# A four-layer graph network on one core: the weighted sum moves one step nearer to the weighing

## The chip, the core and the metric

The kernel runs on one core of a Trainium2 chip. TensorE (PE), VectorE (DVE), ScalarE (ACT) and GpSimd (POOL) work side by side. Each has its own instruction stream and waits only on semaphores. SyncE (SP) issues most plain transfers, and GpSimd issues the indirect ones. The metric is the device time of one execution in microseconds, as the median of several runs: 4893.64 us before the change.

## The reference

There are 50,000 nodes with 256 features, 25,000 random edges and one self-loop for each node. Four layers run one after the other, and each adds its result to x and normalises the sum:

```
x = layernorm(x + L0(x))   # neighbour sum, 256->512->256, batch normalisation
x = layernorm(x + L1(x))   # two attention layers (4 heads, 1 head), a layernorm and relu between
x = layernorm(x + L2(x))   # attention, 4 heads, relu
x = layernorm(x + L3(x))   # attention, 4 heads
# attention: h = x @ W; e = leaky_relu(es[src] + ed[dst]); w = exp(e - max);
# out = sum over neighbours of w / sum(w) * h[src] + b
```

## The kernel before

The nodes are sorted, padded and cut into 49 groups of 1024 rows (128 partitions by NB = 8 rows). 26 groups hold nodes that have no edge but their own loop: they are called iso here, and attention is a plain product for them. 23 groups hold connected nodes: they are called con. Each con group has one to six **levels**, which is how many neighbour rows each of its nodes needs: sixteen groups have one level, five have two, one has three and the last (group 22) has six.

A first part (to about 1630 us) builds neighbour lists and runs the first layer's two products. It isn't touched. The second part, from L952 on, is a pipeline. A **unit** is one group in one of five passes (t = 0 to 4). t = 0 applies batch normalisation, t = 1 and 2 are the two attentions of the second layer, and t = 3 and 4 are those of the third and the fourth. `schedule` (L56) writes out the order of the 245 units, with 14 empty places among them, as a list of 259 **steps**. A con unit of pass t+1 can start only when all con groups of pass t have been stored, so each pass needs iso units around it. The con groups of a pass come in the order of `orders[t]`: 0 to 10, 21 down to 11, and the six-level group 22 last; in the last pass it is 0 to 10 and then 22 down to 11.

Every engine walks the same list, and does the stages of different units in its step s (L955):
- DVE `weigh(unit s)`: adds the attention terms of the group's own rows and of its gathered rows, and takes the maximum (L1233 to L1244). Only con units with t > 0 have this and the exponential.
- ACT `exponentials(unit s)` (L1413), last in ACT's step.
- DVE `value` and `spread` of unit s-2 (`TO_SUM`): multiplies and adds the own and the gathered rows and the residual (L1258 to L1339), then row statistics (L1350 to L1357). `shift` of unit s-3 (L1365) ends DVE's step.
- ACT `scale` of unit s-3 (L1420, L1422), first in ACT's step.
- ACT `normalise` of unit s-4 (L1439), four pairs of rows.
- PE product of unit s-5 (transposes L1505, matmuls L1516 and L1528). ACT copies the transposed pairs out (L1450, L1453), and then the results: four pairs of rows for con (L1461), two halves for iso in t = 0 and 3 (L1465). `product` in ACT's stream mixes normalise and these copies in a loop of j = 0 to 5. An iso result of t = 1 or 2 is taken by DVE's `take` at s-6 (L1377, L1379), the first thing in DVE's step.
- SP stores the rows, and loads own rows into five buffers (`load_steps`) and residuals into two; POOL gathers the neighbour rows, eight indirect transfers for each level (L1127), into six buffers (`gather_steps`), and in the last pass it scatters the normalised rows to the output, eight transfers for each unit (L1138 con, L1142 iso).

A gather of a level waits until the level six before it has been summed. A six-level unit needs all six buffers at once.

In the prediction "c3.7" is the con unit of group 7 in pass 3, and "i4.12" the iso unit of group 12 in pass 4.

Of the kernel before, what the change touches and what calls it, by code (L numbers as in the profile page):

```python
# [50 lines left out]
def has_residual(v):  # L51

    return v.t == 0 or (v.con and v.t > 1)


def schedule(CON, ISO, n_levels, FLY, LAG, OWN=4):  # L56

    orders = {t: list(range(11)) + list(range(CON - 2, 10, -1)) + [CON - 1] for t in range(4)}  # L60
    orders[4] = list(range(11)) + list(range(CON - 1, 10, -1))
    between = 8
    total = 5 * ISO
    share = (total - 4 * between - 4 * (sum(n_levels) - CON)) / (5 * CON)

    turn = [(0, b, 0) for b in range(FLY)]
    spaced = []

    def next_iso():
        n = len(spaced)  # L70
        ready = [(at, b) for b, (t, g, at) in enumerate(turn) if g < ISO and at <= n]
        if not ready:
            return None
        b = min(ready)[1]
        t, g, _ = turn[b]
        turn[b] = (t + 1, g, n + LAG) if t < 4 else (0, g + FLY, n + LAG)
        return Unit(False, t, g)

    used, due = 0, 0.0
    for t in range(5):  # L80
        for g in orders[t]:

            due += (2 if t == 4 else 0.75) * share + (n_levels[g] - 1 if t else 0)
            while used < int(due):
                v = next_iso()
                if v is None and t and n_levels[g] == 1:
                    break
                used += v is not None
                spaced.append(v)
            spaced.append(Unit(True, t, g))  # L90
        if t < 4:
            for _ in range(between):
                v = next_iso()
                used += v is not None
                spaced.append(v)
            due += between
    while used < total:
        v = next_iso()
        used += v is not None
        spaced.append(v)  # L100
    i = k = r = w = job = pair = slot = row_pair = 0
    iso_slots = {True: 0, False: 0}
    holds = [None] * OWN
    loads, kept, moved = [0] * OWN, [0] * OWN, {}
    for s, v in enumerate(spaced):
        if v is None:
            continue
        v.s, v.i, v.pair, v.slot = s, i, pair, slot
        i += 1
        if v.con:  # L110
            v.k, v.b = k, k % OWN
            v.before, holds[v.b] = holds[v.b], v
            loads[v.b] += 1
            v.loads = loads[v.b]
            k += 1
            if v.t in (0, 2, 3):
                kept[v.b] += 1
                v.kept = kept[v.b]
            if v.t > 0:
                v.w, v.job, v.levels = w, job, n_levels[v.g]  # L120
                w += 1
                job += v.levels
            if v.t < 4:
                v.row_pair = row_pair
                row_pair += 4
                slot += 4
        else:
            if v.t < 4:
                v.iso_slot = iso_slots[v.t in (0, 3)]
                iso_slots[v.t in (0, 3)] += 2  # L130
                slot += 2
        if has_residual(v):
            v.r = r
            r += 1
        if v.t == 4:

            chain = (v.con, v.b if v.con else v.g % FLY)
            moved[chain] = moved.get(chain, 0) + 128
            v.moved = moved[chain]
        if v.t < 4:  # L140
            pair += 4
    return spaced
# [80 lines left out]
def fast_path(nc, ctx, a, out, n_nodes, n_loops, flag):  # L223
# [6 lines left out]
    CON = G - ISO  # L230
# [56 lines left out]
    def at_least(e, name, n):  # L287
        if n > 0:
            e.wait_ge(sem(name), n + (goes_on[name][1] if name in goes_on else 0))

    def done(ins, name):
        ins.then_inc(sem(name), 1)
# [26 lines left out]
    with whole:  # L319
# [632 lines left out]
        OWN, GOT, RES, FLY, NORMS = 5, 6, 2, 3, 4  # L952
        KEPT = (0, 2, 3)

        TO_SUM, TO_SCALE, TO_NORM, TO_PRODUCT, TO_TAKE = 2, 3, 4, 5, 6  # L955

        TO_ROWS, TO_SENT = 6, 7
        LAG = TO_TAKE - TO_SUM
        units = schedule(CON, ISO, n_levels, FLY, LAG, OWN)
        steps = len(units)  # L960
        gather_at = gather_steps(units, 3, GOT, TO_SUM)
# [14 lines left out]
        with second:  # L976
# [61 lines left out]
            def unit(s):  # L1038
                return units[s] if 0 <= s < steps else None
# [10 lines left out]
            with nc.Block() as block:  # L1050
# [349 lines left out]
                def _(e):  # L1400
# [7 lines left out]
                    def exponentials(v):  # L1408
                        if v is None or not v.con or v.t == 0:
                            return  # L1410
                        m = (v.levels + 1) * HEADS[v.t] * NB
                        at_least(e, "weighed", v.w + 1)
                        done(e.activation(weight[v.w % 2][:, 0:m], weight[v.w % 2][:, 0:m], ACT.Exp), "exp")  # L1413
# [10 lines left out]
                    def normalise(v, these):  # L1424

                        if v is None:
                            return
                        n = norms[v.i % NORMS]
                        if these == 0:
                            at_least(e, "shift", v.i + 1)  # L1430
                            if not v.con and v.t == 0 and v.g >= FLY:
                                moved(e, iso[4, v.g - FLY])
                        for j in range(2 * these, 2 * these + 2):
                            if v.con:
                                x = y = own[v.b][:, j, 0:C]
                            else:
                                x = value_of(v)[:, j, :]
                                y = kept_of(v)[:, j, :] if v.t in (0, 2) else x
                            ins = e.activation(y, x, ACT.Identity, bias=n[:, SH, j:j + 1], scale=n[:, RS, j:j + 1])  # L1439
                        if these == 3:  # L1440
                            done(ins, "normed")

                    def evac_xT(v, j):
                        n = v.pair + j
                        at_least(e, "turned2", n + 1)
                        at_least(e, "mm", n - 2)
                        bank = psum[:, (n % 2) * 512:(n % 2 + 1) * 512].rearrange("p (k n) -> p k n", k=KC)
                        if v.t == 1:
                            for k in range(KC):
                                ins = e.activation(xT[n % 3][:, k, :], bank[:, k, :], ACT.Relu, bias=lnb_col[:, k:k + 1],  # L1450
                                                   scale=lng_col[:, k:k + 1])
                        else:
                            ins = e.activation(xT[n % 3][:], bank, ACT.Copy)  # L1453
                        done(ins, "xT2")

                    def evac_rows(v, j):
                        at_least(e, "mm", v.pair + j + 1)
                        if j == 0:
                            at_least(e, f"rows_out{v.k % 2}", 16 * (v.k // 2))
                        p = slot(v.slot + j).rearrange("p (n w) -> p n w", n=2)  # L1460
                        done(e.activation(rows[v.k % 2][:, 2 * j:2 * j + 2, :], p[:, :, 0:RW], ACT.Copy), "rows")  # L1461

                    def copy_iso(v, i):
                        at_least(e, "mm", v.pair + 2 * i + 2)
                        done(e.activation(value_of(v)[:, 4 * i:4 * i + 4, :],  # L1465
                                          slot(v.slot + i).rearrange("p (n c) -> p n c", c=C), ACT.Copy), "iso_copy")

                    def product(v, w):
                        has = v is not None and v.t < 4
                        for j in range(6):  # L1470
                            if has and j < 4:
                                evac_xT(v, j)
                            if 1 <= j < 5:
                                normalise(w, j - 1)
                            if has and v.con and j >= 2:
                                evac_rows(v, j - 2)
                            if has and not v.con and v.t in (0, 3) and j in (3, 5):
                                copy_iso(v, (j - 3) // 2)

                    for s in range(steps + TO_TAKE + 1):  # L1480
                        scale(unit(s - TO_SCALE))
                        product(unit(s - TO_PRODUCT), unit(s - TO_NORM))
                        exponentials(unit(s))

                @block.tensor
                def _(e):
# [1629 lines left out]
```

How the kernel before makes its waits and increments, by code:

```python
    def at_least(e, name, n):  # L287
        if n > 0:
            e.wait_ge(sem(name), n + (goes_on[name][1] if name in goes_on else 0))
# [255 lines left out]
                    def settle():  # L545
                        e.wait_ge(sem("dve"), n_done[0])
# [616 lines left out]
                    def settle():  # L1163
                        e.wait_ge(sem("dve2"), n_done[0])
# [105 lines left out]
                    def gathered_single(v):  # L1270
# [1 line left out]
                        w = weight[v.w % 2]  # L1272
                        weights(v)
                        x = res[v.r % RES]
                        at_least(e, f"res_in{v.r % RES}", 16 * (v.r // RES + 1))
                        for j in range(NB):
                            o = own[v.b][:, j, 0:C]
                            ins = stt(out=o, in0=o, scalar=w[:, j:j + 1], in1=x[:, j, :], op0=ALU.mult, op1=ALU.add)
                            if j < NB - 1:
                                go(ins)
                        done(ins, "res_used")
                        e.wait_ge(sem("res_used"), v.r + 1)
                        settle()
                        for k in range(v.levels):
                            x = got[(v.job + k) % GOT]
# [5 lines left out]
                                    go(ins)  # L1291
                            done(ins, "got_used")
                            e.wait_ge(sem("got_used"), v.job + k + 1)
                            settle()
# [495 lines left out]
                @block.sync  # L1790
# [21 lines left out]
                            n += 16  # L1812
                    e.wait_ge(sem("edges_in"), 32)
                    e.wait_ge(sem("weights_in"), n)
```

## Time and profile before

| | |
|---|---|
| median of 3 runs | 4893.64 us (4892.19 to 4897.81) |
| profiled execution, its own time | 4880.14 us |
| its span | 4878.4 us, granted TensorE clock 0.878 of full |
| PE busy | 3582.6 us, 73% |
| DVE busy | 3135.6 us, 64% |
| ACT busy | 2412.7 us, 49% |
| POOL busy | 3142.6 us, 64% |

The shares are means over stages that differ. Passes 1, 2 and 3 with con units run from about 2050 to 3970 us, the last pass from about 4040 us to the end. The pipeline's steps last 10 to 14 us each, and what ends a step has to be read in each stage.

### The profile page before, as it was taken

The numbers are of one execution on the slowest core, as the hardware profiler recorded it, in microseconds if no ns is written. First come the engines' busy times: TensorE is split into PE (matmuls) and PEld (weight loads), VectorE is DVE, ScalarE is ACT, GpSimd is POOL, SyncE is SP. The second block draws the span as 40 slices with busy tenths as digits, with TensorE's granted clock in tenths as the row PEclk, the third lists the DMA queues.
The fourth block names the chain that finished last, engine by engine and source line by source line (L and its number), as shares of the span: only waits on it lengthen the run. The fifth ranks groups of instructions, "written<-read, shape, count | busy, mean of one in ns | idle before, by whom it ended". The sixth has DMA issues, their size and how long they took to land. (4 is left out here: it accounts for less than half of the span.)

```text
span 4878.4 us, 54635 instructions
## 1 busy us (share of the span) xinstructions
PE 3582.6 (73%) x18056; PEld 2969.8 (61%) x18056; DVE 3135.6 (64%) x6324; ACT 2412.7 (49%) x5027; POOL 3142.6 (64%) x2666
## 2 busy tenths in 40 slices
PE   4999999888999599677776778857757857144352
PEld 4888888777888477556655556646646645033231
DVE  5876632222323788497785677764999668837774
ACT  1333333222333477576675657555656655433443
POOL 3225775877777787387572565534688555876887
PEclk9999999999999899889888889979989978576675
DMA  3223334555543699656673798756788854564552
GB/s 120 106 104 117 108 104 125 139 135 146 153 135 131 229 317 261 181 180 182 153 202 84 209 344 243 242 170 150 257 315 255 240 137 135 201 145 108 168 144 105
DMA packets 293701, 850.96 MB, mean 174 GB/s; under 512 B 61472, under 2 KB 171206, under 8 KB 238886
## 3 DMA queue, kind: packets, MB, share of 16 engines
q1 hardware_dynamic: 158278, 550.97, 30.6%
q0 software_dynamic: 129088, 292.36, 28.0%
q10 hardware_dynamic: 6048, 4.07, 0.3%
q8 instruction: 147, 2.41, 0.2%
q14 instruction: 140, 1.15, 0.1%
HBM read 520.08 MB, written 327.12 MB: 174 GB/s over the span
## 5 line engine op out<-in xcount | busy, mean ns | idle before, releaser
L1127 POOL DMA_INDIRECT f_got<-fast_rows,f_pos x936 | 1088.9, 1163 | 577.5 <-issue 279.6
L1516 PE MATMUL f_psum<-f_WG,f_xTs 128*128 128x264 f32 x2944 | 802.6, 405 | 215.6 <-ACT f_xTs L1453 154.5
L1528 PE MATMUL f_psum<-f_WG,f_xTs 128*128 128x256 f32 x2496 | 686.2, 408 | 228.0 <-ACT f_xTs L1453 183.6
L1516 PEld LDWEIGHTS f_psum<-f_WG,f_xTs 128*128 128x128 f32 x2944 | 525.6, 199 | 355.2 <-ACT f_xTs L1453 173.4
L929 PE MATMUL f_psum<-f_xT,f_W 128*128 128x256 f32 x3136 | 725.2, 385 | 1.3 <-ACT f_xT L871 1.3
L939 PE MATMUL f_psum<-f_W,f_hid 128*128 128x256 f32 x3136 | 711.2, 380 | 8.5 <-DVE f_z L787 8.5
L1528 PEld LDWEIGHTS f_psum<-f_WG,f_xTs 128*128 128x128 f32 x2496 | 460.5, 206 | 340.3 <-ACT f_xTs L1453 197.8
L939 PEld LDWEIGHTS f_psum<-f_W,f_hid 128*128 128x128 f32 x3136 | 597.6, 191 | 90.5 <-issue 8.9
L929 PEld LDWEIGHTS f_psum<-f_xT,f_W 128*128 128x128 f32 x3136 | 592.4, 194 | 77.1 <-ACT f_xT L871 1.7
L512 POOL DMA_INDIRECT f_xg<-x,f_perm x392 | 394.0, 1005 | 348.8 <-PE f_psum L920 201.4
L1505 PE MATMUL f_psum<-f_ident,f_iso 128*128 128x128 f32 x1664 | 266.5, 299 | 440.3 <-ACT f_iso L1439 440.3
L880 ACT ACTIVATE f_hid<-f_psum,f_b_col 128x256 f32<-128x256 f32 x784 | 307.6, 475 | 561.6 <-PE f_psum L929 561.6
L787 DVE COPY f_z<-f_psum 128x512 f32<-128x512 f32 x196 | 134.1, 689 | 695.2 <-PE f_psum L939 691.5
L1439 ACT ACTIVATE f_iso<-f_iso,f_norms 128x256 f32<-128x256 f32 x1040 | 547.6, 590 | 13.9 <-DMA out<-f_iso,f_perm 13.9
L1453 ACT ACTIVATE f_xTs<-f_psum 128x512 f32<-128x512 f32 x588 | 334.3, 592 | 419.3 <-PE f_psum L1505 419.3
L1505 PEld LDWEIGHTS f_psum<-f_ident,f_iso 128*128 128x128 f32 x1664 | 217.3, 156 | 490.5 <-ACT f_iso L1439 453.1
L1439 ACT ACTIVATE f_own<-f_own,f_norms 128x256 f32<-128x256 f32 x920 | 490.2, 591 | 0.0
L1350 DVE BATCH_NORM_STATS2 f_stats<-f_iso 128x6 f32<-128x256 f32 x1040 | 351.9, 411 | 160.0 <-ACT f_iso L1465 157.9
L1142 POOL DMA_INDIRECT out<-f_iso,f_perm x208 | 289.5, 1392 | 238.9 <-ACT f_iso L1439 178.3
L1127 POOL DMA_INDIRECT f_lists_buf<-fast_rows,f_pos x184 | 218.8, 1189 | 168.3 <-DMA fast_rows<-f_row 85.2
L1505 PE MATMUL f_psum<-f_ident,f_own 128*128 128x128 f32 x1472 | 217.1, 283 | 143.6 <-ACT f_own L1439 143.6
L1350 DVE BATCH_NORM_STATS2 f_stats<-f_own 128x6 f32<-128x256 f32 x920 | 311.7, 411 | 3.9
(253 smaller groups left out, 5875.3 us busy)
## 6 DMA issues: line engine op xcount, KB each, us to landing
f_res<-fast_x SPq DMA_DIRECT2D x118, 1024.0 KB
fast_rows<-f_row SPq DMA_DIRECT2D x92, 1056.0 KB, 6.5
f_own<-fast_rows SPq DMA_DIRECT2D x92, 1056.0 KB, 9.1
fast_x<-f_own SPq DMA_DIRECT2D x69, 1024.0 KB, 5.6
fast_x<-f_xg SPq DMA_DIRECT2D x49, 1024.0 KB, 6.2
fast_h<-f_z SPq DMA_DIRECT2D x49, 1024.0 KB, 4.3
f_iso<-fast_h SPq DMA_DIRECT2D x26, 1024.0 KB, 11.4
f_own<-fast_h SPq DMA_DIRECT2D x23, 1024.0 KB, 11.7
```

The lines of the kernel that those rows point to most:

```text
L512: landed(e.indirect_dma_start(xg[b][:, j % NB, :], None, x_in, by_index(perm[:, j:j + 1])), f"x_in{b}")
L880: ins = e.activation(hid[n % 2][:, f, :], psum[:, at:at + 2 * P], ACT.Relu, bias=b1_col[:, f:f + 1])
L929: ins = e.matmul(psum[:, at:at + 2 * P], W1[:, k, f * P:(f + 1) * P], xT[n % 3][:, k, :], start=(k == 0), stop=(k == KC - 1))
L939: ins = e.matmul(psum[:, at:at + C], hid[n % 2][:, f, j * P:(j + 1) * P], W2[:, f, :], start=(f == 0), stop=(f == FC - 1))
L1127: landed(e.indirect_dma_start(got[n % GOT][:, j, :], None, rows_dram[v.t], by_index(pos[k][:, col:col + 1])), f"got_in{n % GOT}")
L1142: landed(e.indirect_dma_start(out, by_index(perm[:, col:col + 1]), value_of(v)[:, j, :], None), f"iso_moved{v.g % FLY}")
L1350: go(e.bn_stats(st[:, j, :], own[v.b][:, j, 0:C] if v.con else value_of(v)[:, j, :]))
L1439: ins = e.activation(y, x, ACT.Identity, bias=n[:, SH, j:j + 1], scale=n[:, RS, j:j + 1])
L1453: ins = e.activation(xT[n % 3][:], bank, ACT.Copy)
L1505: ins = e.transpose(psum[:, at:at + P], x, ident[:])
L1516: e.matmul(p[:, i * 512:i * 512 + RW], xT[n % 3][:, k, i * P:(i + 1) * P], WG[v.t + 1][:, k, :], start=(k == 0), stop=False)
L1528: e.matmul(p[:, at:at + C], xT[n % 3][:, k, i * P:(i + 1) * P], w, start=(k == 0), stop=False)
```

## The change

The sum of a unit moves from the second step after its weighing to the next one, and every later stage comes one step sooner with it. The distances between the sum and the later stages stay. The exponential of unit s moves on ACT from behind the whole product of its step to a place ahead of the last copies (j = 5). In the last pass, the six-level group comes first instead of twelfth. The limits of the load, gather and residual steps follow the new numbers. In the list that `schedule` writes, the first 201 places stay as they are. The last pass then begins with c4.22 at step 208 and c4.0 at step 210 (before: c4.0 at 201, c4.22 at 228). The list has 260 places, 15 of them empty.

```diff
-    orders[4] = list(range(11)) + list(range(CON - 1, 10, -1))
+    orders[4] = [CON - 1] + list(range(11)) + list(range(CON - 2, 10, -1))
...
-        TO_SUM, TO_SCALE, TO_NORM, TO_PRODUCT, TO_TAKE = 2, 3, 4, 5, 6
-
-        TO_ROWS, TO_SENT = 6, 7
+        TO_SUM, TO_SCALE, TO_NORM, TO_PRODUCT, TO_TAKE = 1, 2, 3, 4, 5
+
+        TO_ROWS, TO_SENT = 5, 6
...
-                    def product(v, w):
+                    def product(v, w, weighed):
                         has = v is not None and v.t < 4
                         for j in range(6):
+                            if j == 5:
+                                exponentials(weighed)
                             if has and j < 4:
                                 evac_xT(v, j)
...
                     for s in range(steps + TO_TAKE + 1):
                         scale(unit(s - TO_SCALE))
-                        product(unit(s - TO_PRODUCT), unit(s - TO_NORM))
-                        exponentials(unit(s))
+                        product(unit(s - TO_PRODUCT), unit(s - TO_NORM), unit(s))
```

## Rows read from the trace of the kernel before

**Rows 1.** The page, part 4: the chain that ended last, shares of the span by engine.
```profile
POOL 12%; DVE 9%; PE 6%; issue 3%; DMA 1%; ACT 1%; POOLq 0%; SPq 0%; ACTq 0%
```

**Rows 2.** Stretches: length; busy PE, PEld, DVE, ACT, POOL; granted clock, DMA share, GB/s.
```profile
2051.00:2564.00 513.00, 373.25 (x1968) 297.16 (x1967) 421.35 (x889) 360.45 (x777) 379.24 (x288) 0.87 0.63 179
2718.00:3235.00 517.00, 392.87 (x2047) 311.60 (x2045) 384.65 (x1223) 332.40 (x703) 270.96 (x267) 0.90 0.84 268
3364.00:3904.00 540.00, 402.86 (x2127) 320.89 (x2126) 458.54 (x908) 329.42 (x698) 360.68 (x264) 0.90 0.80 254
4085.00:4302.00 217.00, 65.98 (x298) 51.74 (x297) 191.72 (x387) 102.27 (x223) 178.22 (x128) 0.63 0.53 190
4302.00:4403.00 101.00, 41.44 (x214) 33.06 (x212) 14.89 (x54) 31.29 (x63) 76.64 (x80) 0.72 0.70 134
```

**Rows 3.** DVE's idle time at L1233, L1237 (2051 to 3904), then L1237 (3985 on).
```profile
  DMA f_own<-fast_rows: 34.4, 7
...
  DMA f_got<-fast_rows,f_pos: 28.7, 4
...
  DMA f_got<-fast_rows,f_pos: 105.5, 10
```

**Rows 4.** DVE's timeline around the sum of c3.7: start, us, engine, line, tiles.
```profile
3505.28 2.70 DVE L1350 BATCH_NORM_STATS2 f_stats<-f_iso 128x6 f32<-128x256 f32 x8
3509.41 0.23 DVE L1244 TENSOR_TENSOR f_weight<-f_sums,f_top 128x64 f32<-128x64 f32 x1
3509.65 0.17 DVE L1258 TENSOR_SCALAR f_weight<-f_weight 128x32 f32<-128x32 f32 x1
3527.00 0.19 DVE L1233 TENSOR_TENSOR f_sums<-f_own 128x32 f32<-128x32 f32 x1 [3.26 <-DMA f_own<-fast_rows]
```

**Rows 5.** ACT's timeline at the same place.
```profile
3505.48 0.28 ACT L1420 ACTIVATE f_norms<-f_norms,f_eps_col 128x8 f32<-128x8 f32 x1
3516.28 0.60 ACT L1461 ACTIVATE f_row<-f_psum 128x528 f32<-128x528 f32 x1
```

**Rows 6.** DVE and ACT over one pair of steps, c3.19 and i1.16.
```profile
3662.25 2.29 DVE L1303 TENSOR_TENSOR f_own<-f_own,f_weight 128x2048 f32<-128x2048 f32 x1
3679.19 0.17 DVE L1357 TENSOR_TENSOR f_norms<-f_norms 128x8 f32<-128x8 f32 x1
3685.69 2.29 DVE L1303 TENSOR_TENSOR f_own<-f_own,f_weight 128x2048 f32<-128x2048 f32 x1
...
3680.92 0.28 ACT L1420 ACTIVATE f_norms<-f_norms,f_eps_col 128x8 f32<-128x8 f32 x1
3689.44 1.08 ACT L1439 ACTIVATE f_iso<-f_iso,f_norms 128x256 f32<-128x256 f32 x2
```

**Rows 7.** DVE and ACT before the sum of c1.16, the largest lead.
```profile
2428.15 0.19 DVE L1255 TENSOR_TENSOR f_weight<-f_weight,f_mult 128x32 f32<-128x32 f32 x1
2436.03 1.08 ACT L1439 ACTIVATE f_own<-f_own,f_norms 128x256 f32<-128x256 f32 x2
```

**Rows 8.** DVE waits for the last gather of c1.22.
```profile
2578.37 0.19 DVE L1237 TENSOR_TENSOR f_sums<-f_got,f_own 128x32 f32<-128x32 f32 x1 [14.45 <-DMA f_got<-fast_rows,f_pos]
```

**Rows 9.** POOL in the last pass: first gather, first scatter, after c4.22, last scatter.
```profile
3990.88 0.98 POOL L1127 DMA_INDIRECT f_got<-fast_rows,f_pos  x1 [0.30 <-issue]
...
4085.08 1.00 POOL L1138 DMA_INDIRECT out<-f_own,f_perm  x1 [44.46 <-ACT f_own L1439]
...
4431.65 2.36 POOL L1127 DMA_INDIRECT f_got<-fast_rows,f_pos  x1 [28.46 <-DVE f_own L1309]
...
4863.43 0.97 POOL L1142 DMA_INDIRECT out<-f_iso,f_perm  x1 [0.30 <-issue]
```

**Rows 10.** DVE: statistics of i1.18 and i2.18; first instruction of the sum of c4.22.
```profile
3996.15 2.71 DVE L1350 BATCH_NORM_STATS2 f_stats<-f_iso 128x6 f32<-128x256 f32 x8 [6.82 <-ACT f_iso L1465]
...
4035.32 2.71 DVE L1350 BATCH_NORM_STATS2 f_stats<-f_iso 128x6 f32<-128x256 f32 x8
...
4410.63 0.18 DVE L1259 TENSOR_TENSOR f_total<-f_weight 128x32 f32<-128x32 f32 x1
```

## Prediction

> **What bounds the kernel now.** I read the page first, to see that no engine is full and that the chain of work changes hands all the time; its largest share is GpSimd's 12% [rows 1]. So the question is which engine ends a step in each stretch, and I read the busy time by stretch [rows 2]. In passes 1, 2 and 3 VectorE is busy 421 of 513, 385 of 517 and 459 of 540 us. TensorE, with a little over two thirds of its time, is second. A con step of one level costs VectorE 14.1 us in pass 3 (c3.7, 3509.65 to 3523.74) and a light iso step 4.4 [rows 4]; ScalarE, bound to TensorE's product, needs 11.4 to the third copied pair of its step [rows 5]. The kernel is quick there because VectorE, after a light iso step, runs ahead of ScalarE and TensorE, and spends the lead on the next heavy sums. Then I read what VectorE waits for: 34.4 us for own rows and 28.7 for gathered rows in the three passes [rows 3]. In the last pass GpSimd sets the pace: from its first scatter to its last it stops for more than a few us only once, 28.5 us, and VectorE waits 105.5 us for gathers there [rows 3, 9].
>
> **What the change takes away.** Weighing comes one step later relative to everything else, while loads and gathers keep their distance to the step that frees their buffer. Each of the seven waits for own rows is under 11 us, one step, and so is gone: at most 34.4 us. So are the gather waits of passes 1 to 3, at most 28.7, of which 14.5 is the last level of c1.22 [rows 3, 8]. The fill and the drain gain nothing: the first two steps were empty before, and the one that drops at the end comes back as an empty place in the longer list. Loads, keeps, row stores and scatters are all issued after the same product or normalisation as before, in the same order on SP; POOL's gathers likewise. I cost them at nothing, and if residual loads, which get one step less of a head start where steps are sparse, came late, VectorE would pay some us in pass 2.
>
> **What the change adds.** Only two things are new on an engine's path: VectorE's sum of a con unit waits for an exponential that ScalarE issues just one step earlier, behind the fourth normalised pair and the third copied pair; and ScalarE waits there, with the last copy queued behind it, for the weighing of that same step. So VectorE can't start a con sum before ScalarE is near the end of the step before. Its lead is taken away. One place in rows: the sum of c3.7 started at 3509.65, right after a light iso step that began at 3505.28 [rows 4]. ScalarE began its step at 3505.48 and issued the third copied pair at 3516.28, for 0.60 us [rows 5]. The exponential would start at 3516.9, and the sum, some 0.4 us of exponential and hand-over later, at 3517.3 instead of 3509.65: 7.6 us. Against that stands the own-row wait of 3.26 just behind it [rows 4]. The net cost of this group is about 4 us.
>
> I read the two times in the same way for all con sums. In 20 places of passes 1 to 3 the sum starts over 4 us ahead of that point (4 in pass 1, 8 in each other), by 4.4 to 9.6; the longest is c1.16, at 2428.15 against the end of the fourth pair at 2437.1 and of the copy after it [rows 7]. They come to 144 us (33, 59, 52). That is the ceiling of the cost. What of it lasts depends on what VectorE waits for next.
>
> - **Pass 3** has few waits to give back. The three groups of three con and one iso lose 8.3, 7.3 and 8.1 and regain 4.7, 3.3 and 1.3: 14. In the two-level stretch a con step and an iso step alternate. The pair of c3.19 and i1.16 took 3685.69 - 3662.25 = 23.4 us. Changed, ScalarE starts its iso step when the statistics are done (3679.36, 17.1 after the first wide multiply), needs 3690.52 - 3680.92 = 9.6 to the end of its fourth pair, and 0.4 and 1.8 of small operations follow: 28.9 [rows 6]. So 5.5 for this pair, 3.2 for the next, 7.7 for the one that leads in; the next regains 1; c3.13 loses 5.1 and regains 2.3. Together 14.4 + 5.5 + 3.2 + 7.7 - 1 + 2.8 = 32.6, and some 0.3 for each hand-over that nothing covers: 34. Before c3.22, the sum waits in the same manner behind ScalarE's fourth transposed pair: 5.
> - **Pass 1**: c1.10's lead falls on a wait for TensorE and costs nothing. From c1.17 to c1.11 leads of 6.8, 9.6 and 8.6 were spent; after the own-row wait and a shift wait of 4.7, some 19 remain. The c1.22 wait gives back 5 of them, not 14.5, because the next iso step then waits for its product: 14.
> - **Pass 2**: two leads are repaid by own-row waits, the other six mostly by waits for TensorE and for residuals: 6, between 0 and 30. DMA engines are 84% busy there [rows 2], and a slower pace can only help them.
>
> Passes 1 to 3 therefore cost 14 + 6 + 34 + 5 = 59 us, between -40 (every wait gone, hardly a lead lost) and +110 (the ceiling less all waits and a little more).
>
> **The last pass** starts after i4.17's scatter at 3990.88 in both. Before, five levels were gathered, then POOL stood 44.5 us until the first con unit was normalised, then 488 transfers took 4864.4 - 4085.1 - 28.5 = 750.8 us, 1.539 each [rows 9]. After, six levels are gathered (60 us), and POOL has nothing more to do until the sum of c4.22 frees the first buffer. That sum stands 14 places behind unit i0.20. The last iso unit ahead of it follows i2.18's chain by two turns of four steps, each 39.2 us (i1.18 to i2.18, 3996.1 to 4035.3): its statistics start at 4035.3 + 2 x 39.2 = 4113.7 [rows 10]. ScalarE gets to j = 5 of its step some 8 us later, so the sum starts at 4122. From its first instruction to the release of POOL passed 4431.65 - 4410.63 = 21.0 us [rows 9, 10]: POOL resumes at 4143, with 480 transfers left, 739 us at the same rate: 4882 against 4864.4. That is 18 us later. POOL's two stops, 44.5 + 28.5 = 73 us, become one of 92.
>
> That rate hangs on VectorE: 128 transfers took 217 us while VectorE was busy for 88% of it, and 80 took 101 us while it was busy for 15%: 1.70 against 1.26 each [rows 2]. If the idle VectorE was what made the gathers of c4.22 quick, and the rest goes at 1.6, the pass loses 47 us; at 1.45 it gains 25. I keep 1.539, since VectorE's work beside those transfers is about the same sum.
> The Trainium skill, "SBUF — State Buffer", section "Who interferes with whom", says that a VectorE instruction with two inputs in SBUF shuts out only GpSimd instructions that read SBUF. It infers that descriptor generation is not hindered by it. By that rule the transfers would not slow beside the sums, 480 of them would take 605 us at 1.26, and the pass would gain about 116 us. The rows speak against it.
>
> **The sum.** 59 + 18 = 77 us on the profiled execution's own 4880.1 us: 4957. Its time is 13.5 under the median of the runs shown, 4893.6, which I take as the base: 4971 us.
>
> **The rivals.**
> 1. *The leads weren't needed* (0.20). ScalarE and TensorE end the steps, and a VectorE that starts later catches up. For it: TensorE is busy for over 70% of passes 1 to 3 and the waits for it come behind many iso steps. Against it: ScalarE itself waits for the weighing behind most heavy sums. Leads and waits cancel and the last pass costs its 18: 4912.
> 2. *The waits were the limit* (0.22). Own rows and gathers set the pace, 34.4 + 28.7 us go, a third of the pass 3 loss stays (11), and the last pass has one stop of the old length instead of two (28.5 less): 81 less, 4813 at the best, and 4845 if the leads of pass 1 and 2 cost half of my terms and the stop is 20 us longer. It decides if VectorE's lead was always eaten by a transfer before it did good. I take 4845 for it.
> 3. *Transfers don't slow beside VectorE* (0.03): in the last pass all 480 run at the 1.26 us of the stretch where VectorE was idle. 59 - 116 = -57: 4837. This is what the Trainium skill's rule quoted above would make of it.
> 4. *Nothing to measure* (0.07): the waits removed in passes 1 to 3 pay for the leads and the last pass is neutral, 4894.
>
> **How the numbers follow.** My forecast has 0.48. Slower by over 0.2% (what a measurement of this kernel can tell from no change; 10 us) are the forecast and rival 1: 0.68. Faster are rivals 2 and 3: 0.25. Within is rival 4: 0.07. The forecast's own range is 4925 to 5015, from 30 less in passes 1 and 2 and the faster transfers to the ceiling in pass 2 with the slower ones. The whole range has to reach into the faster cases: 4848 to 5012.
>
> **What would show it.** Right: VectorE idle at the first line of the weights (L1255, L1258, L1259) behind ScalarE's L1413, some 5 to 8 us at each of the 20 places, a kind of wait that isn't there now; no idle time at L1233; pass 3, from the sum of c3.0 to that of c3.22, about 34 us longer; one stop of POOL of about 90 us after the gathers of c4.22 and none after. It is wrong if the pairs of the two-level stretch still take 23 to 26 us, or if POOL resumes before 4143 plus the delay so far. If only the size of the last pass is off, the microseconds for each transfer will tell.

## The result, and the profile after

| | before | after |
|---|---|---|
| median of 4 runs, us | 4892.9 (4885.4 to 4897.8) | 4978.6 (4976.7 to 4980.3) |
| ratio | | 1.0179, 95% interval 1.0166 to 1.0193 |
| the profiled execution's own time, us | 4880.1 | 4976.7 |
| its span, us | 4878.4 | 4974.9 |
| mean granted clock | 0.878 | 0.866 |

The change costs 85.7 us by the medians, where 77 were forecast. The two profiled executions lie 96.5 us apart, since the one of before was 13 us under its median; the readings below compare these two. Kernels 1 and 8 of the experiments have the code of before throughout passes 1 to 3, and in their profiles these passes end 11.9 and 12.8 us later than in that of before. A lateness of some 12 us there is thus no sign of a change.

The page of the kernel after, busy time and chain of work by engine (the second answers to [rows 1]):
```profile
PE 3622.5 (73%) x18056; PEld 3002.4 (60%) x18056; DVE 3143.6 (63%) x6324; ACT 2408.7 (48%) x5027; POOL 3130.3 (63%) x2666
...
POOL 12%; DVE 9%; PE 7%; issue 3%; ACT 2%; POOLq 0%; ACTq 0%; DVEq 0%
```
The shares look like those of before. The page alone doesn't say what went wrong, so the next view is the one by stretch, of after, with the columns of [rows 2]: about the same units of passes 1, 2 and 3, then three parts of the last pass.
```profile
2051.00:2566.00 515.00, 366.64 (x1870) 291.39 (x1868) 412.50 (x868) 339.83 (x737) 365.07 (x286) 0.85 0.57 168
2736.00:3265.00 529.00, 392.81 (x2040) 312.61 (x2037) 386.02 (x1208) 332.58 (x705) 275.02 (x265) 0.88 0.82 261
3432.00:3978.00 546.00, 401.21 (x2040) 318.42 (x2039) 432.09 (x841) 318.25 (x674) 327.86 (x248) 0.86 0.78 241
...
4064.00:4124.00 60.00, 47.55 (x262) 38.32 (x261) 21.93 (x69) 39.45 (x81) 45.38 (x49) 0.94 0.80 152
4124.00:4214.00 90.00, 65.39 (x336) 52.42 (x336) 49.96 (x106) 44.93 (x92) 0.84 (x1) 0.84 0.16 13
4214.00:4960.00 746.00, 268.90 (x1170) 210.10 (x1170) 516.65 (x1016) 303.23 (x656) 599.84 (x480) 0.64 0.52 158
```
In pass 3 VectorE is now busy for 432 of 546 us, 79%; before it was 459 of 540, 85% [rows 2]. Its work over the whole span is the same within 0.3% (3143.6 and 3135.6 us), so VectorE stands idle more. In the last pass POOL issues one instruction in 90 us.

What ended VectorE's idle time, of after: at L1233 and L1237 in passes 1 to 3, at L1255, L1258 and L1259, and at L1237 in the last pass (us, times). They answer to [rows 3].
```profile
  DMA f_own<-fast_rows: 1.2, 1
...
  DMA f_got<-fast_rows,f_pos: 0.3, 1
...
  ACT f_weight L1413: 80.1, 38
  ACT f_weight L1413: 52.1, 19
  ACT f_weight L1413: 16.4, 22
...
  DMA f_got<-fast_rows,f_pos: 101.9, 9
```
The 34.4 and 28.7 us of waits for rows are gone, and 148.6 us of waits for the exponential stand in their place (39.8, 40.3 and 52.1 in passes 1, 2 and 3, 16.4 in the last). In the last pass the waits for gathers are nearly the same, 101.9 against 105.5.

VectorE, then ScalarE, of after, around the sum of c3.7; they answer to [rows 4] and [rows 5]:
```profile
3543.81 0.23 DVE L1244 TENSOR_TENSOR f_weight<-f_sums,f_top 128x64 f32<-128x64 f32 x1
3549.93 0.18 DVE L1258 TENSOR_SCALAR f_weight<-f_weight 128x32 f32<-128x32 f32 x1 [5.82 <-ACT f_weight L1413]
...
3549.08 0.60 ACT L1461 ACTIVATE f_row<-f_psum 128x528 f32<-128x528 f32 x1
3549.57 0.25 ACT L1413 ACTIVATE f_weight<-f_weight 128x64 f32<-128x64 f32 x1
3550.14 0.61 ACT L1461 ACTIVATE f_row<-f_psum 128x528 f32<-128x528 f32 x1 [0.32 <-PE f_psum L1519]
```
The weighing is done at 3544.04. ScalarE only comes to the exponential at 3549.57, behind the third copied pair, and VectorE stands for 5.82 us with the sum ready to start. Before, the same sum followed the light iso step at once.

The pair of c3.19 and i1.16, VectorE, then ScalarE; they answer to [rows 6]:
```profile
3716.41 2.29 DVE L1303 TENSOR_TENSOR f_own<-f_own,f_weight 128x2048 f32<-128x2048 f32 x1
3733.52 2.70 DVE L1350 BATCH_NORM_STATS2 f_stats<-f_iso 128x6 f32<-128x256 f32 x8
3745.03 0.18 DVE L1258 TENSOR_SCALAR f_weight<-f_weight 128x32 f32<-128x32 f32 x1 [6.70 <-ACT f_weight L1413]
3746.60 2.29 DVE L1303 TENSOR_TENSOR f_own<-f_own,f_weight 128x2048 f32<-128x2048 f32 x1
...
3733.56 0.30 ACT L1420 ACTIVATE f_norms<-f_norms,f_eps_col 128x8 f32<-128x8 f32 x1 [6.76 <-DVE f_norms L1357]
3738.91 0.60 ACT L1453 ACTIVATE f_xTs<-f_psum 128x512 f32<-128x512 f32 x1 [2.87 <-PE f_psum L1506]
3743.67 1.08 ACT L1439 ACTIVATE f_iso<-f_iso,f_norms 128x256 f32<-128x256 f32 x2
3744.66 0.27 ACT L1413 ACTIVATE f_weight<-f_weight 128x96 f32<-128x96 f32 x1
```
The two engines now wait for each other in turn: ScalarE 6.76 us for VectorE's statistics, then VectorE 6.70 us for ScalarE's exponential. The pair takes 3746.60 - 3716.41 = 30.2 us instead of 23.4. The start of ScalarE's step came where forecast (3733.56 - 3716.41 = 17.15 us, forecast 17.1); the end of its fourth pair took 11.2 us where 9.6 had been read, because ScalarE waited 2.87 us for TensorE's transposes, where it had waited 1.28 in the step that was read. Of these 1.6 us the small operations behind gave 0.4 back, so the pair took 1.3 more than forecast.

POOL, of after, in the last pass: the first gather after its stop, and the last scatter; they answer to [rows 9].
```profile
4214.21 2.37 POOL L1127 DMA_INDIRECT f_got<-fast_rows,f_pos  x1 [89.37 <-DVE f_own L1309]
...
4959.36 0.97 POOL L1142 DMA_INDIRECT out<-f_iso,f_perm  x1 [0.30 <-issue]
```
It stops once, for 89.37 us. One measure recurs below, the **delay**: how much later the statistics of a unit start than those of the same unit before. At i1.18, behind passes 1 to 3, it is 4070.49 - 3996.15 = 74.3 us [rows 10]; at the last con unit, c4.11, 98.4. Since the execution of before was a quick one, part of each delay is not the change's: against the profiles of kernels 1 and 8 the 74.3 are 62.

### The profile page after: what moved, and what is told of

Read it like the earlier page. It is cut to its first block and busy times, and to the rows that moved or that the text cites. A ratio compares the mean times of both kernels' runs of the same rounds, so it can differ in the third digit from the quotient of the medians.

```text
span 4974.9 us, 54635 instructions
## 1 busy us (share of the span) xinstructions
PE 3622.5 (73%) x18056; PEld 3002.4 (60%) x18056; DVE 3143.6 (63%) x6324; ACT 2408.7 (48%) x5027; POOL 3130.3 (63%) x2666
## 3 DMA queue, kind: packets, MB, share of 16 engines
q10 hardware_dynamic: 6048, 4.07, 0.3%
## 5 line engine op out<-in xcount | busy, mean ns | idle before, releaser
L1127 POOL DMA_INDIRECT f_got<-fast_rows,f_pos x936 | 1076.1, 1150 | 677.2 <-issue 278.1
L1517 PE MATMUL f_psum<-f_WG,f_xTs 128*128 128x264 f32 x2944 | 819.5, 412 | 241.9 <-ACT f_xTs L1453 164.3
L1529 PE MATMUL f_psum<-f_WG,f_xTs 128*128 128x256 f32 x2496 | 699.4, 415 | 317.1 <-ACT f_xTs L1453 242.8
L1517 PEld LDWEIGHTS f_psum<-f_WG,f_xTs 128*128 128x128 f32 x2944 | 536.6, 203 | 384.3 <-ACT f_xTs L1453 182.5
L1529 PEld LDWEIGHTS f_psum<-f_WG,f_xTs 128*128 128x128 f32 x2496 | 469.2, 210 | 432.3 <-ACT f_xTs L1453 257.3
```

What stands on the lines that cost most here:

```text
L1127: landed(e.indirect_dma_start(got[n % GOT][:, j, :], None, rows_dram[v.t], by_index(pos[k][:, col:col + 1])), f"got_in{n % GOT}")
L1517: e.matmul(p[:, i * 512:i * 512 + RW], xT[n % 3][:, k, i * P:(i + 1) * P], WG[v.t + 1][:, k, :], start=(k == 0), stop=False)
L1529: e.matmul(p[:, at:at + C], xT[n % 3][:, k, i * P:(i + 1) * P], w, start=(k == 0), stop=False)
```

## The experiments

Two theories were to be told apart. **The lead theory**: the sum waits for ScalarE's exponential, which eats VectorE's lead, and the removed waits for rows were worth next to nothing, because VectorE only got to them early. **The transfer theory** (rival 2 of the prediction, turned round): the rows' waits were real, and the loss comes from somewhere else, the order of the last pass or a longer pipeline of ScalarE and TensorE behind it. Ratios are to the kernel before on the same chip, with their 95% intervals.

**1. The new order alone.** Before, with the last pass in the order of after:
```
-    orders[4] = list(range(11)) + list(range(CON - 1, 10, -1))
+    orders[4] = [CON - 1] + list(range(11)) + list(range(CON - 2, 10, -1))
```


> The stages stay as before; only the last pass begins with its six-level group. Theory (two separate losses: leads in passes 1 to 3, a longer stop of POOL in the last pass): about 4893 + 18 to 25 = 4911 to 4918 us; passes 1 to 3 unchanged within 3 us, one stop of POOL of about 90 us after the gathers of c4.22, then 480 transfers at about 1.55 us. Rival (the new order costs nothing or pays, the loss is all in the stages): 4893 or less.

Measured: 4912.1 us, 1.0051 (1.0035 to 1.0068), 24.2 us over before on that chip. POOL's one stop in its last pass:
```profile
4147.03 2.37 POOL L1127 DMA_INDIRECT f_got<-fast_rows,f_pos  x1 [84.41 <-DVE f_own L1309]
```
The 73 us of stops became 84.4, and the 480 transfers behind them took 4893.9 - 4147.0 = 746.9 us. From i1.18 to the last con unit this kernel is 18.5 us longer than before, where the prediction had 18. The order costs its part without any of the stage shift. Passes 1 to 3 were expected unchanged within 3 us and are 11.9 later at i1.18, on unchanged code.

**2. The stages alone.** After, with the order of before: the same line the other way round.

> The stages are moved as in the change, the last pass keeps its old order. Theory: the leads cost the same 74 us up to c3.22 as in the changed kernel, and the last pass costs what it did, so 4893 + 60 to 75 = 4953 to 4968 us. Rival (stage shift and order must go together; the six-level group in the middle now costs less because its buffers come free one step sooner): under 4945.

Measured: 4968.5 us, 1.0168 (1.0148 to 1.0187), 80.6 us over before on that chip and at the upper end of what was expected. VectorE waits 147.1 us for the exponential, and the delay at c3.22 is 78.8 us against 74.0 in the full change. So passes 1 to 3 lose the same with either order. The last pass was expected to cost what it did, but is 10.4 us longer (delay 79.8 at i1.18, 90.2 at the last con unit): POOL's two stops are 53.2 and 29.8 us instead of 44.5 and 28.5. The two halves, 0.51% and 1.68%, add up to 2.19%, and the change costs 1.79%: each lengthens POOL's stops, by 10.0 us in this kernel and by 11.5 in kernel 1, but together they lengthen them by only 16.5. What the order adds on top of the shift is 0.11%, less than the intervals can tell from nothing.

**3. The exponential at the end.** After, with the exponential behind ScalarE's last copy:
```
-                            if j == 5:
-                                exponentials(weighed)
...
                         product(unit(s - TO_PRODUCT), unit(s - TO_NORM), unit(s))
+                        exponentials(unit(s))
```


> The changed kernel with the exponential back behind the last copies of ScalarE's step. Theory (VectorE's sum waits for the place of the exponential in ScalarE's step): at each of the 20 places the exponential comes some 1.0 to 1.4 us later (one copy and its wait), so 15 to 30 us on top: 4994 to 5009 us, VectorE's idle time behind the exponential up from 149 us. Rival (the loss is ScalarE held in front of its last copy, which starves TensorE): it falls, to about 4930.

Measured: 5011.0 us, 1.0259 (1.0242 to 1.0276), 0.8% over the change. The waits for the exponential grow from 148.6 to 185.0 us and the delay at c3.22 from 74.0 to 100.4. The direction of the lead theory holds. Its size was expected as 4994 to 5009 us and is 2 us above that by the median, some 10 by the ratio.

**4. The exponential earlier.** Kernel 2, with the exponential at j = 2 or 3 of ScalarE's step when the unit before is a light iso unit:
```
-                            if j == 5:
+                            if j == (5 if light is None or light.con or light.t == 0 else 3 if light.t in (2, 3) else 2):
                                 exponentials(weighed)
```


> The moved stages with the old order of the last pass, and the exponential of a con unit that follows a light iso unit put before the third (t = 1, 4) or the fourth (t = 2, 3) transposed pair; behind a con unit or an iso unit of t = 0 it stays at j = 5. Theory (the lead is lost only because of where ScalarE issues the exponential): most of the 5 to 8 us at each of 20 places comes back, 60 to 75 us less than with the stages alone, and the transfer waits stay gone: 4870 to 4905 us. Rival (a lead of one step can't be had once the sum is next to the weighing, or ScalarE waiting in mid product starves TensorE): 4940 or more.

Measured: 4914.2 us, 1.0056 (1.0039 to 1.0073). VectorE's idle time at L1255, L1258, L1259 of this kernel:
```profile
  ACT f_weight L1413: 46.5, 38
  ACT f_weight L1413: 16.4, 19
  ACT f_weight L1413: 7.4, 22
```
The waits fall from 147.1 to 70.3 us, the delay at c3.22 from 78.8 to 24.5, the time by 54 us: moving one instruction of 0.25 us gives back two thirds of what the shift costs. The miss is instructive. I had expected 4870 to 4905, with the removed row waits as a gain once the exponential is out of the way. No such gain appears: the delay never goes clearly below zero in any pass. Nor do the row waits all stay away: 11.2 us for gathers and 4.7 for own rows are there in passes 1 to 3.

**5 and 6. The exponential left out**, in the change and in before:
```
-                                top[:, 0:n].unsqueeze(1).to_broadcast([P, v.levels + 1, n]), ALU.subtract), "weighed")
+                                top[:, 0:n].unsqueeze(1).to_broadcast([P, v.levels + 1, n]), ALU.is_equal), "weighed")
...
-                        at_least(e, "exp", v.w + 1)
+                        at_least(e, "weighed", v.w + 1)
...
-                        at_least(e, "weighed", v.w + 1)
-                        done(e.activation(weight[v.w % 2][:, 0:m], weight[v.w % 2][:, 0:m], ACT.Exp), "exp")
+                        return
```
VectorE writes weights of 0 and 1 itself, with as many instructions as before. Without the exponential the output is not the reference's, so these two kernels serve for their times alone.

> The changed kernel with ScalarE's exponential of the attention weights left out: VectorE writes a 0/1 weight itself in the same instruction (is_equal in place of subtract), so its sum waits for nothing of ScalarE's. All other instructions and transfers stay. Theory: the 149 us of waits behind the exponential go, and with them the loss of passes 1 to 3 (74 us at the sum of c3.22); the last pass keeps its 18 to 24 us. So 4880 to 4915 us, 65 to 100 less than the changed kernel. Rival (the loss comes from where ScalarE and TensorE stand in the shorter pipeline, or from loads): above 4945.

> The same cut in the kernel before, as the control. Theory: a sum never waited there for its exponential, and ScalarE only loses its waits for the weighing, which in most steps are followed by a wait for the statistics of the same engine: 4860 to 4893 us. If the waits for own and gathered rows (63 us in passes 1 to 3) were worth anything, the cut changed kernel is ahead of this one by 10 to 40 us at the sum of c3.22; if VectorE's lead only turned into those waits, they stand within 10 us.

Measured: the change without exponential 4895.1 us, 1.0034 (1.0022 to 1.0046); before without it 4866.5 us, 0.9967 (0.9956 to 0.9978). The distance of the two falls from 86 us to 28.6. VectorE's waits at L1237 and L1233 in passes 1 to 3, first of the change without exponential, then of before without it:
```profile
  DMA f_got<-fast_rows,f_pos: 22.0, 3
  DMA f_lists_buf<-fast_rows,f_pos: 8.7, 2
...
  DMA f_own<-fast_rows: 2.4, 1
```
```profile
  DMA f_got<-fast_rows,f_pos: 29.9, 6
...
  DMA f_own<-fast_rows: 28.9, 7
```
In this pair the shift takes 26.5 us of own-row waits away and adds none for an exponential. Yet at c3.22 the change stands at 3943.6 and before at 3936.9: it is 6.7 us later, not 26 earlier, and two profiles of the same code can differ by more than 6.7 (last section). So the own-row waits were worth nothing that can be seen: a wait that VectorE reaches only because it is early is not a cost. The waits for gathers are back in both, 30.7 and 29.9 us. In the change they are gone (0.3 us) because VectorE comes late, and not because of the new distance between the stages. The 28.6 us lie in the last pass: from i1.18 to the last con unit it is 24.6 us longer than before's in the one, 3.1 shorter in the other. The distance of 28.6 is 4.4 us more than the order's cost in kernel 1 (24.2 us by the medians), which is less than the intervals can tell from nothing. With the exponential out of the way, nothing measurable is left of the stage shift. Leaving it out also takes away ScalarE's wait for the weighing, so this pair doesn't part the two; kernels 3 and 4, which only move the exponential, do more for that.

**7. The position of the exponential alone.** Before, with the exponential ahead of the last copies as in the change, the sum still two steps behind:
```
+                            if j == 5:
+                                exponentials(weighed)
...
-                        exponentials(unit(s))
```


> The kernel before with only the exponential moved ahead of ScalarE's last copies, still two steps ahead of its sum. Theory: nobody waits for the exponential, so the place is worth -5 to +10 us: 4888 to 4903. Rival (holding the last copy behind the weighing starves TensorE): 4920 or more.

Measured: 4893.5 us, 1.0034 (1.0021 to 1.0047). VectorE never waits for the exponential here. ScalarE does wait for the weighing, with the last copy behind it:
```profile
3535.05 0.60 ACT L1461 ACTIVATE f_row<-f_psum 128x528 f32<-128x528 f32 x1
3539.71 0.26 ACT L1413 ACTIVATE f_weight<-f_weight 128x64 f32<-128x64 f32 x1 [4.07 <-DVE f_weight L1244]
3539.87 0.59 ACT L1461 ACTIVATE f_row<-f_psum 128x528 f32<-128x528 f32 x1
```
So the part that the prediction named and didn't price, "ScalarE waits there, with the last copy queued behind it", costs about 0.3%, 13 us by the medians and 16 by the ratio, when VectorE is late. In the change itself VectorE is early at most of these places, so I don't expect this price simply to add to its terms; no run shows how much of it is there.

**8 to 10. Could the last pass be had cheaper?** In the order of after, POOL stands idle because the six-level unit is summed only 14 places behind i0.20. Kernel 8 is kernel 1 with three iso units fewer ahead of that sum:
```
-            due += (2 if t == 4 else 0.75) * share + (n_levels[g] - 1 if t else 0)
+            first = t == 4 and g == CON - 1
+            due += (2 if t == 4 else 0.75) * share + (2 if first else n_levels[g] - 1 if t else 0)
...
+            due += n_levels[g] - 3 if first else 0
```


> The stages as before, the six-level group first in the last pass, but with two instead of five extra iso units ahead of it and the other three behind it: it stands at step 204 instead of 208. Theory (POOL's stop ends with the first freed buffer of c4.22, and from there its transfers set the end): its stop falls from about 84 to about 45 us, its 480 transfers still take 739 to 750 us, so 40 us under the order alone and 15 to 25 under the kernel before: 4866 to 4880 us. Rival (VectorE or the chains of iso units set the end of the last pass): no gain against the order alone, 4905 or more.

Kernel 9 is before with each level added right after it is multiplied, so that the first gather buffer comes free sooner:
```
                             go(tt(heads_of(x, H), heads_of(x, H), col_of(w[:, (k + 1) * n:(k + 2) * n], NB, H), ALU.mult))
-                        for k in range(v.levels):
                             settle()
```


> The kernel before, with VectorE adding each gathered level right after it is multiplied, instead of multiplying all levels first. The instructions are the same; the first buffer of a six-level sum comes free after three wide instructions instead of eight, about 11 us sooner. Theory (POOL's stops in the last pass go straight into the time): the 28.5 us stop after c4.22's gathers falls to about 17, the time by 6 to 14 us: 0.997 to 0.999 of before. Rival (the end of the last pass is set by something else once POOL runs sooner, as the short gap suggested): no difference, 0.999 to 1.001.

Kernel 10 has both edits.

> The same cut of the release put on the kernel with the short gap (six levels first in the last pass at step 204, stages as before). Theory: its stop of 54 us falls to about 43, the time by 6 to 14 us against the short gap alone (1.0006 of before): 0.998 to 0.9995. Rival: no difference, 1.000 to 1.002.

Measured: 4885.5 us, 1.0006 (0.9997 to 1.0015); 4887.6, 1.0013 (1.0003 to 1.0024); 4889.7, 1.0018 (1.0009 to 1.0028). All three missed on the high side. Kernel 10 fell into the range of its rival, kernel 9 just above that of its own, and kernel 8 between its theory and its rival. POOL's stops in the last pass, first of kernel 8, then of kernel 9 (the one behind the gathers of c4.22), then of kernel 10:
```profile
4117.38 2.36 POOL L1129 DMA_INDIRECT f_got<-fast_rows,f_pos  x1 [54.03 <-DVE f_own L1311]
...
4156.63 1.00 POOL L1140 DMA_INDIRECT out<-f_own,f_perm  x1 [12.77 <-ACT f_own L1441]
```
```profile
4429.72 2.37 POOL L1127 DMA_INDIRECT f_got<-fast_rows,f_pos  x1 [16.60 <-DVE f_own L1308]
```
```profile
4097.41 2.37 POOL L1129 DMA_INDIRECT f_got<-fast_rows,f_pos  x1 [43.58 <-DVE f_own L1310]
```
Kernel 8 shortens the stop from 84.4 to 54.0 us, and a new one of 12.8 appears behind it, where the next scatter waits for a normalised unit: 0.45% better than kernel 1, no better than before. (Line numbers are two higher in kernels 8 and 10, where two lines were added.) Kernel 9 cuts its stop from 28.5 [rows 9] to 16.6, and its last pass is 5.8 us shorter. Kernel 10 cuts the first stop to 43.6 and its second grows to 18.8.

Why does so little of this reach the time? The 528 transfers of the last pass, gathers and scatters, give most of the answer. The table has them from the start of the first to the end of the last:

| kernel | stops, us | all the rest, us | transfers beside wide instructions |
|---|---|---|---|
| before | 72.9 | 800.6 | 132 |
| after | 89.4 | 805.9 | 144 |
| 1 | 84.4 | 807.6 | 146 |
| 8 | 66.8 | 807.5 | 143 |
| 9 | 61.3 | 807.2 | 140 |
| 10 | 62.3 | 815.3 | 149 |

The last column counts the transfers that overlap with one of VectorE's wide multiplies or additions (128x2048). Two of POOL's transfers, then VectorE beside them, in after:
```profile
4303.81 2.00 POOL L1142 DMA_INDIRECT out<-f_iso,f_perm  x1 [0.30 <-issue]
4308.44 0.97 POOL L1142 DMA_INDIRECT out<-f_iso,f_perm  x1 [0.30 <-issue]
...
4302.68 2.29 DVE L1327 TENSOR_TENSOR f_iso<-f_iso,f_bn_add 128x2048 f32<-128x2048 f32 x1
4305.01 2.29 DVE L1339 TENSOR_TENSOR f_iso<-f_iso,f_res 128x2048 f32<-128x2048 f32 x1
4307.33 2.71 DVE L1350 BATCH_NORM_STATS2 f_stats<-f_iso 128x6 f32<-128x256 f32 x8
```
From i1.18 on, the 101 transfers of after that lie for over 60% of their time beside such an instruction last 2.04 us on average. The 379 that touch none last 0.96, and none of them over 1.03, whether VectorE is idle, busy with its row statistics, or busy with an addition that takes one input from PSUM (L1377, L1379, 1.2 us each; 22 transfers beside these last 0.95). A transfer that a shorter stop lets start sooner can therefore come to lie beside a wide instruction. In kernels 8 and 10 this eats the whole gain, 6.1 us of stops against 6.9 and 10.6 against 14.7; in kernel 9 it eats 6.6 of 11.6.

Kernel 9 is still not quicker than before. Its delay at i1.18 is 10.6 us, but kernel 10, which has the same edit, has 3.6 there, and kernels 1 and 8, which have none, 11.9 and 12.8: the traces don't show that the edit costs time in passes 1 to 3. Some 2 us of the loss of kernels 9 and 10 lie outside the profiled span, as their times are 3.8 to 4.2 us above their spans on average, against 1.8 in before. The rest stays open.

## Why the prediction came out right

The forecast had the direction, the size and the place of the loss: 77 us against 85.7. Its whole range of 4848 to 5012 also held no change and a gain, so landing inside it says little. Its upper end lies below that of the forecast's own range, 5015, and the lower end of that one, 4925, isn't what the terms named for it give (30 and 43 us less: 4898). The terms are the harder test. Pass 2 can't be judged from these profiles, and one thing that the forecast named, ScalarE's wait for the weighing, got no price. Term by term, against the delay of the same unit in the profile:

| term | forecast, us | measured, us |
|---|---|---|
| pass 1 | 14 | 19.6 (delay -2.0 at c1.0, +17.6 at c1.22) |
| pass 2 | 6 (0 to 30) | 12.8 (+30.4 at c2.22) |
| pass 3 and c3.22 | 39 | 43.6 (+74.0 at c3.22) |
| last pass | 18 | 24.1 (+74.3 at i1.18, +98.4 at c4.11) |
| sum | 77 | 98.4 in the profiles (with the -2.0 ahead of c1.0), 85.7 by the medians |

- **The ceiling** of 144 us of lost leads in 20 places of passes 1 to 3: there 17 waits for the exponential are over 4 us, 114.7 us together (4, 6 and 7 places, where 4, 8 and 8 were forecast). The 148.6 us above also hold the short ones and the last pass. The largest is 9.15 us before the sum of c1.16, forecast from [rows 7] as 9.6 at the most. Before c3.7, 5.82 us of the 7.6.
- **No idle time at L1233**: 1.2 us is left of 34.4. Right; but this term gave no time back, as kernels 5 and 6 show. The forecast set these waits off against the leads one by one, and the runs bear that out: a lead that was spent on a wait anyway was not worth having. The waits were not the limit, so rival 2 (4845) is out.
- **Pass 3** is nearly 5 us longer than forecast. The pairs of the two-level stretch take 30.2 and 30.9 us (3716.41, 3746.60, 3777.52), not 28.9: ScalarE's step was read from a place where TensorE was less late. That makes 3.3 of the 4.6 us. A step of one level between two others takes 15.3 us (c3.5 to c3.6, 3510.37 to 3525.67) where it took 14.1 (3476.36 to 3490.45), but 0.9 of the 1.2 is the weighing, which now falls into this step and before stood in a neighbouring one; 0.3 is the hand-over that was counted.
- **Pass 2** had the widest bounds, and the 12.8 lie inside them. That it came out doubled can't be told: kernels 1 and 8 lose 10.4 and 8.1 us between c1.22 and c2.22 with the code of before. Against their profiles the pass costs 2 to 5 us, and passes 1 to 3 together 62, where 59 were forecast.
- **POOL** resumed at 4214.2, where 4143 + 74 = 4217 was forecast from the delay, after a stop of 89.4 (forecast 92), and stopped no more. By its letter this is one of the forecast's own signs of being wrong, which named no tolerance; it is 3 us. The 480 transfers took 4960.3 - 4214.2 = 746 us, 1.554 each, where 1.539 was taken: 7 us more. So POOL's last transfer ended 21.6 us later beyond the delay at i1.18, where 18 were forecast: 16.5 of it is the longer stop, and 5.3 are in the transfers themselves (the table of kernels 8 to 10).
- **The base**: the forecast was made against the profiled 4880.1 and then put on the median. The profiled execution of before was 13 us quicker than its median, so the sum of the terms came out 21 us low against the delay and 9 low against the medians. That the total is so near is in part luck: the terms can't be tested to better than some 10 us.
- Rival 1 (leads not needed, 4912) fell: kernel 4, which takes half of the new waits away, is 54 us quicker than kernel 2. Rival 4 (nothing to measure, 4894) lies outside the interval. Rival 3 (transfers not slowed beside VectorE) fell with the 1.554 us: in this stretch VectorE was busy for 516.65 of 746 us, and in the stretch of [rows 2] where it was nearly idle a transfer took 1.26. The Trainium skill, "SBUF — State Buffer", section "Who interferes with whom", infers that descriptor generation isn't hindered by a VectorE instruction with two inputs in SBUF. This case's traces speak against it, by 0.3 us for each transfer over a whole pass, and by 2.04 against 0.96 us for a transfer beside a wide instruction and one without (kernels 8 to 10). A busy VectorE alone doesn't slow a transfer; its wide instructions with two inputs in SBUF do, as far as the traces tell. None of the runs changed VectorE's work alone to prove it, and a transfer also reads its row numbers from SBUF (f_pos, f_perm), so the traces don't tell which part of it waits.

What is shown and what is argued: that the place of the exponential costs most of the time is shown (kernels 3 and 4, with 5 against 6 for what is left); that the removed own-row waits were worth nothing is shown as far as two profiles can tell it, some 10 us (5 against 6); that the order costs about 0.5% by itself is shown (1). How the rest of kernel 4, 0.56%, divides into the remaining 70 us of waits, the hand-overs and ScalarE's own waits for the weighing is argued from kernel 7 and not settled.

## What to carry to other kernels

Idle time of an engine that is early was no cost here, and a wait that took this lead away was: before a stage is moved closer to the one ahead of it, read for each unit when the producer on the other engine would finish, and add up only the leads that are spent on heavy units later. Where a short instruction of one engine gates the long work of another, its place in the first engine's queue is worth more than the work itself: here 0.25 us of exponential, moved a few instructions up in its queue, was worth 54 us. And a stop of POOL that is made shorter isn't all gained: transfers that start sooner may fall beside VectorE's wide instructions, where each took twice as long here. Both have to be counted.

## What the runs showed of the hardware

- The mean granted clock went down a little with the slower pace: 0.85 to 0.88 in passes 1 to 3 of after, where TensorE was busy for 71% to 74% of the time, against 0.87 to 0.90 and 73% to 76% before [rows 2]. What the lower clock adds by itself no run separated from the waits.
- Profiled executions of the same code differ by some 10 us over passes 1 to 3: kernels 1 and 8 have the code of before up to i1.18, and their delay there is 11.9 and 12.8 us; kernels 9 and 10 are alike up to there and differ by 7.0. A term of 5 to 10 us can't be read from one pair of profiles; it takes the ratios of several runs.
- An indirect transfer of GpSimd lasts 0.96 us where no wide VectorE instruction with two inputs in SBUF runs beside it, and 2.04 where one does for most of its time (379 and 101 transfers of after).
- Moving ScalarE's exponential ahead of its last copies costs 0.34% though VectorE never waits for it (kernel 7). ScalarE's wait of 4.07 us for the weighing holds the last copy back there, and these 13 to 16 us had not been a term of the forecast.
